# Projection and causal softmax attention in one unrolled block, with Q and K stored from GpSimd's queue

**Trace summary.** One profiled execution on the slowest core, in us unless ns is written; L12 is line 12 of the kernel. 1 busy time (PEld: TensorE's weight loads), 2 busy tenths in 40 slices (PEclk: granted clock), 3 DMA queues, 4 the chain that ended last, 5 costly groups with the idle time before them and its releaser, 6 DMA issues. The chain is left out here.

```text
span 2623.6 us, 38122 instructions
## 1 busy us (share of the span) xinstructions
PE 2384.7 (91%) x13660; PEld 1028.9 (39%) x13660; DVE 1901.9 (72%) x4142; ACT 1440.9 (55%) x2836; POOL 281.1 (11%) x406
## 2 busy tenths in 40 slices
PE   5758989999999999999999999995688989799898
PEld 3333323333333343333333333321344444466455
DVE  3328879999988888998988888820355555688676
ACT  1323546666777777777777777774111111477454
POOL 3220000000000001100000000001111110100353
PEclk9877989999999999999999999997699999899899
DMA  3453310000111000310000000002101010000001
GB/s 101 153 175 88 85 52 21 21 1 11 31 31 26 27 22 21 101 41 11 11 11 11 1 5 5 5 9 70 35 25 48 24 48 0 1 1 1 1 25 41
DMA packets 93676, 91.84 MB, mean 35 GB/s; under 512 B 10417, under 2 KB 80961, under 8 KB 93505
## 3 DMA queue, kind: packets, MB, share of 16 engines
q1 hardware_dynamic: 93504, 89.62, 11.5%
HBM read 55.37 MB, written 33.82 MB: 34 GB/s over the span
## 5 line engine op out<-in xcount | busy, mean ns | idle before, releaser
L740 ACT ACTIVATE pb<-ps 128x512 f32<-128x512 f32 (+3 forms) x2304 | 1088.1, 587 | 515.3 <-PE ps L709 513.3
L762 DVE TENSOR_REDUCE mx<-ps 128x1 f32<-128x512 f32 (+3 forms) x2176 | 1234.2, 636 | 153.7 <-PE ps L675 150.9
L709 PE MATMUL ps<-qb,kb 98*128 98x512 bf16 (+3 forms) x2304 | 797.1, 367 | 26.4 <-DMA qb<-cr 12.9
L675 PE MATMUL ps<-kb,qb 96*128 96x512 bf16 (+3 forms) x2176 | 743.3, 368 | 7.9 <-DVE mx L762 5.1
L724 PE MATMUL ps<-pb,vb 128*32 128x512 f32 (+2 forms) x4608 | 516.3, 566 | 0.4 <-POOL pb L792 0.4
L709 PEld LDWEIGHTS ps<-qb,kb 98*128 98x128 bf16 x2304 | 220.0, 97 | 402.2 <-ACT pb L740 231.3
L675 PEld LDWEIGHTS ps<-kb,qb 96*128 96x128 bf16 x2176 | 204.4, 98 | 353.0 <-DVE mx L762 221.9
L922 PE MATMUL ps<-w_e,xt_c 128*128 128x512 f32 x512 | 237.9, 613 | 21.9 <-ACT xt_c L1036 21.9
L792 POOL TENSOR_SCALAR_AFFINE_SELECT pb<-pb 128x512 f32<-128x512 f32 x128 | 81.2, 635 | 1537.0 <-ACT pb L740 1537.0
L724 PEld LDWEIGHTS ps<-pb,vb 128*32 128x32 f32 x4608 | 120.4, 109 | 233.6 <-issue 142.8
L922 PEld LDWEIGHTS ps<-w_e,xt_c 128*128 128x128 f32 x512 | 96.3, 195 | 136.4 <-issue 105.6
(11 more groups left out here) (257 smaller groups left out, 1879.5 us busy)
## 6 DMA issues: line engine op xcount, KB each, us to landing
kb<-k_parts SPq DMA_DIRECT2D x192, 64.0 KB, 2.8
qb<-q_parts SPq DMA_DIRECT2D x192, 64.0 KB, 2.5
v_ones<-v_a SPq DMA_DIRECT2D x8, 1024.0 KB, 7.0
vb<-v_ones SPq DMA_DIRECT2D x32, 256.0 KB, 3.5
attn_sums<-ob SPq DMA_DIRECT2D x32, 256.0 KB, 2.2
q_parts<-part SPq DMA_DIRECT2D x24, 256.0 KB, 2.5
k_parts<-part SPq DMA_DIRECT2D x24, 256.0 KB, 4.8
x_a<-in_L_attn_x SPq DMA_DIRECT2D x8, 512.0 KB, 4.7
```

The source lines that it names most:

```text
L675: pe.matmul(ps[:, bank, 0:wide], qb[0:KROWS, n % QSLOTS, j, s * P:(s + 1) * P], kb[g % 2][0:KROWS, j, b * T:b * T + wide], start=True, sto ...
L709: pe.matmul(ps[:, u % SSLOTS, o:T], kb[g % 2][0:SROWS, j, c * P:(c + 1) * P], qb[0:SROWS, n % QSLOTS, j, o:T], start=True, stop=True).then ...
L740: act.activation(pb[:, q % PSLOTS, j, o:T], ps[:, u % SSLOTS, o:T], ACT.Exp).then_inc(sem["probs"], 1)
L762: dve.tensor_reduce(mx[:, n % 2, j, s, at:at + 1], ps[:, bank, 0:wide], AX, ALU.max).then_inc(sem["max_used"], 1)
```

**Starting point.**

| | before |
|---|---|
| time, median of 3 runs | 2632.6 us |
| time of the profiled execution | 2625.34 us |
| its span | 2623.6 us |
| TensorE (PE) busy | 2384.7 us, 91% |
| VectorE (DVE) busy | 1901.9 us, 72% |
| ScalarE (ACT) busy | 1440.9 us, 55% |
| GpSimd (POOL) busy | 281.1 us, 11% |
| mean granted clock of TensorE | 0.954 |

**Reference program.**

```python
x = x + _L0_attn_ref(_layernorm(x), Wq, Wk, Wv, Wout)
x = x + _L0_ffn_ref(_layernorm(x), ...)     # 8 experts, the best 2
x = x + _L1_attn_ref(_layernorm(x), ...)    # Nystrom attention
x = x + _L1_ffn_ref(_layernorm(x), ...)

def _L0_attn_ref(x, Wq, Wk, Wv, Wout):
    q, k, v = (jnp.einsum('bld,dhe->blhe', x, W) for W in (Wq, Wk, Wv))
    a = jnp.einsum('bqhd,bkhd->bhqk', q, k) / Dh ** 0.5
    a = jnp.where(tril, a, NEG_INF)
    a = softmax(a, axis=-1)
    o = jnp.einsum('bhqk,bkhd->bqhd', a, v)
    return jnp.einsum('blhe,hed->bld', o, Wout)
```

**Modification.** The stage `project` goes. Its work becomes items of the one order that `attend` follows: `project_order` puts the loads, the normalization, the products ("q", "v"), the transposes ("turn"), the splitting ("rest") and the stores of the 8 tiles in a row. From the third tile on, three units of row maxima of the first four query tiles follow each product. All of it is one unrolled block without barriers, with x, its transpose, the parts and V in two buffers each; these lie in the memory that the exponentials and the second set of K and V use later. The parts of Q and K are sent to memory from GpSimd's queue, V and all loads from SyncE's. After each tile's stores its Q, K and V are loaded again for the first group of heads. Q and K use two banks of the accumulators in turn and V one, where projection had four and two.

```diff
@@ project(): the stage as it was, taken out @@
-def project(nc, io, k, ps, scr):
...
-        step(-1, start=True, products=False, store=False)
-        step(0, start=True, products=True, store=False)
-        with nc.Fori(1, NT - 1) as i:
-            step(i, start=True, products=True, store=True)
-        step(NT - 1, start=False, products=True, store=True)
-        step(NT, start=False, products=False, store=True)
...
+LEAD = 4
+PER_STEP = 3
+HEAD_SCALE = (DH ** -0.5, 1.0)
+def project_order():
+    maxima = [u for u in MAXIMA if u[0] < LEAD]
+    order = [("load", 0), ("load", 1), ("stats", 0), ("apply", 0), ("turn", 0, 0), ("turn", 0, 1), ("stats", 1), ("apply", 1)]
+    done = turned = 0
+    def step(*items):
+        nonlocal done, turned
+        order.extend(items)
+        if items[0][1] < 2:
+            return
+        for u in maxima[done:done + PER_STEP]:
+            order.append((DIAGONAL,) + u[:2] if u[2] == DIAGONAL else ("m",) + u)
+        done += len(maxima[done:done + PER_STEP])
+        if turned < LEAD - 1 and done >= 2 * PER_STEP + sum(u[0] <= turned for u in maxima):
+            order.append(("t", turned))
+            turned += 1
+    for i in range(NT):
+        if i + 2 < NT:
+            order.append(("load", i + 2))
+        step(("q", i, 0))
+        step(("q", i, 1), ("rest", i, 0))
+        step(("v", i, 0), ("rest", i, 1), ("store", i, 0))
+        if i + 1 < NT:
+            order.append(("turn", i + 1, 0))
+        step(("q", i, 2))
+        if i + 2 < NT:
+            order.append(("stats", i + 2))
+        if i + 1 < NT:
+            order.append(("turn", i + 1, 1))
+        step(("q", i, 3), ("rest", i, 2))
+        if i + 2 < NT:
+            order.append(("apply", i + 2))
+        step(("v", i, 1), ("rest", i, 3), ("store", i, 1))
+    for u in maxima[done:]:
+        order.append((DIAGONAL,) + u[:2] if u[2] == DIAGONAL else ("m",) + u)
+    for n in range(turned, LEAD - 1):
+        order.append(("t", n))
+    return order
...
-    order = attend_order()
+    order = project_order() + attend_order()
...
+    VPROJ, XTURN = 2, AV
+    OTHERS = ("load", "stats", "apply", "rest", "store")
...
-                def load_tile(i):
-                    load_k(0, i)
-                    load_q(i)
-                    load_v(0, i)
-                load_tile(0)
-                load_tile(1)
-                sp.wait_ge(sem["ones_b"], 1)
-                load_ones(0)
-                load_tile(2)
+                def load_x(i):
+                    if i >= 2:
+                        sp.wait_ge(sem["xn"], SUB * (i - 1))
+                        sp.wait_ge(sem[f"x_in{i % 2}"], 16 * (i // 2))
+                    sp.dma_start(x[:, i % 2], io["L0_attn_x"].rearrange("o (i s p) d -> (o i) p s d", s=SUB, p=P)[i]).then_inc(sem[f"x_in{i % 2}"], 16)
+                def load_w():
+                    for i, name in enumerate(("L0_attn_Wq", "L0_attn_Wk", "L0_attn_Wv")):
+                        sp.dma_start(w[:, i], io[name].rearrange("(c p) h e -> p c (h e)", p=P)).then_inc(wsem["in_"], 16)
                 for st in order:
                     n = st[1]
-                    if st[0] == "t":
+                    if st[0] == "load":
+                        load_x(n)
+                        if n == 0:
+                            load_w()
+                    elif st == ("store", 0, 0):
+                        sp.wait_ge(sem["ones_b"], 1)
+                        load_ones(0)
+                    elif st[0] == "store" and st[2] == 1:
+                        sp.wait_ge(sem["v"], 2 * n + 2)
+                        sp.dma_start(scr.v.rearrange("(i s p) n -> i p s n", s=SUB, p=P)[n],
+                                     v[:, n % 2].rearrange("p s h e -> p s (h e)")).then_inc(sem["v_out"], 16)
+                        sp.wait_ge(sem[f"q_out{n % 2}"], 48 * (n // 2 + 1))
+                        load_q(n)
+                        sp.wait_ge(sem[f"k_out{n % 2}"], 48 * (n // 2 + 1))
+                        load_k(0, n)
+                        sp.wait_ge(sem["v_out"], 16 * (n + 1))
+                        load_v(0, n)
+                    elif st[0] == "t":
                         send_rows(n)
-                        if n + 3 < NT:
-                            load_tile(n + 3)
                     elif st[0] == "s" and G * CHUNK_NO[st[1:3]] + st[3] == G * LAST_CHUNK[n] + G - 1 and n + QSLOTS < NTL:
...
+                    if st[0] == "q":
+                        i, o = st[1:]
+                        a, c = o // DC, o % DC
+                        if (i, o) == (0, 0):
+                            pe.wait_ge(wsem["in_"], 48)
+                        if o == 0:
+                            pe.wait_ge(sem["xt"], DC * (i + 1))
+                        if 4 * i + o >= 2:
+                            pe.wait_ge(sem["rest"], 4 * i + o - 1)
+                        for ic in range(DC):
+                            mm = pe.matmul(ps[:, o % 2, :], w[:, a, ic, c * P:(c + 1) * P], xt[:, i % 2, ic, :],
+                                           start=(ic == 0), stop=(ic == DC - 1))
+                        mm.then_inc(sem["qk_ps"], 1)
+                        continue
...
+                    if st[0] in OTHERS:
+                        continue
...
+                        elif u == 0:
+                            pe.wait_ge(sem["rest"], 4 * NT)
+                            pe.wait_ge(sem["v"], 2 * NT)
...
-                    if st[0] == "s":
+                    if st[0] == "q":
+                        i, o = st[1:]
+                        a, c = o // DC, o % DC
+                        act.wait_ge(sem["qk_ps"], 4 * i + o + 1)
+                        if i >= 2 and c == 0:
+                            act.wait_ge(sem[f"{'qk'[a]}_out{i % 2}"], 48 * (i // 2))
+                        act.activation(qkp[:, i % 2, a, 0, c, :], ps[:, o % 2, :], ACT.Copy, scale=HEAD_SCALE[a]).then_inc(sem["p1"], 1)
+                    elif st[0] == "rest":
+                        i, o = st[1:]
+                        a, c = o // DC, o % DC
+                        act.wait_ge(sem["rest"], 4 * i + o + 1)
+                        act.activation(qkp[:, i % 2, a, 1, c, :], rest[:, o, :], ACT.Copy).then_inc(sem["p2"], 1)
...
+                    elif st[0] == "s":
                         c, j = st[2:]
                         q = CHUNK_NO[(n, c)]
                         u = G * q + j
                         o = query_offset(n, c)
+                        if u == 0:
+                            act.wait_ge(sem["p3"], 4 * NT)
...
-                for i, u in enumerate(ring):
+                for u in order:
                     n = u[1]
+                    if u[0] == "stats":
+                        dve.wait_ge(sem[f"x_in{n % 2}"], 16 * (n // 2 + 1))
+                        ln_stats(dve, ch, x[:, n % 2], st, mv, sem["var"])
+                        continue
+                    if u[0] == "apply":
+                        if n:
+                            dve.wait_ge(sem["xt_ps"], DC * n)
+                        ln_apply(dve, x[:, n % 2], xn, mv, rstd, sem["rstd"], n + 1, sem["xn"])
+                        continue
+                    if u[0] == "rest":
+                        o = u[2]
+                        a, c = o // DC, o % DC
+                        dve.wait_ge(sem["p1"], 4 * n + o + 1)
+                        if n:
+                            dve.wait_ge(sem["p3"], 4 * (n - 1) + o + 1)
+                        dve.scalar_tensor_tensor(out=rest[:, o, :], in0=ps[:, o % 2, :], scalar=HEAD_SCALE[a],
+                                                 in1=qkp[:, n % 2, a, 0, c, :], op0=ALU.mult, op1=ALU.subtract).then_inc(sem["rest"], 1)
+                        continue
+                    if u not in ring_no:
+                        continue
+                    i = ring_no[u]
...
+                ch = Chain(pool, sem["pool"])
                 pool.memset(onesb[:, :], 1.0).then_inc(sem["ones_b"], 1)
                 pool.wait_ge(sem["ones_b"], 1)
+                def store_parts(i, a):
+                    done = sem[f"{'qk'[a]}_out{i % 2}"]
+                    pool.wait_ge(sem["p3"], 4 * i + 2 * a + 2)
+                    for m in range(3):
+                        pool.dma_start((scr.q, scr.k)[a].rearrange("a (c p) (i n) -> i a p c n", c=DC, n=T)[i, m],
+                                       qkp[:, i % 2, a, m]).then_inc(done, 16)
+
+                pool.memset(v[:, :, :, :, DH:2 * DH].rearrange("p b s h e -> p (b s h) e"), 1.0).then_inc(wsem["ones"], 1)
+                pool.wait_ge(wsem["ones"], 1)
+                for st in order:
+                    if st[0] == "stats":
+                        ln_rstd(pool, ch, mv, rstd, k.neghalf, sem["var"], SUB * (st[1] + 1), sem["rstd"])
+                    elif st[0] == "rest":
+                        i, o = st[1:]
+                        a, c = o // DC, o % DC
+                        pool.wait_ge(sem["p2"], 4 * i + o + 1)
```

(87 more changed lines are left out.)

**Forecast.** TensorE and its waits set the time: 70 us of losses regained, about 30 us of TensorE work moved into slack, less 6, 15 and 28 us, gains about 51 us, giving 2582 us, range 2552 to 2614 us.

**Effect.** The kernel now needs 3.0% less time.

The changed kernel took 2552.8 us (median of 4 runs, 2548.09 to 2556.42) beside 2632.8 us for the kernel before on the same chip: a ratio of 0.970, with a 95% interval of 0.967 to 0.972. It is 80 us faster. The forecast was 51 us, and the time lies at the lower edge of the range of 2552 to 2614 us.

A forecast was written before the change was run, and what follows sets the result against it.

The forecast's parts named there:

- some 70 us are lost where projection hands over to attention: From 180 to 400 us TensorE idles 42 us and slower clocks cost about 28 us more; the change regains these losses.
- projection ends near 188 us, 6 us later than before: End of the fused projection, with 14 us for each of the first two tiles and 20 us for each later one.
- 33 us of maxima follow: Behind the projection, the 52 units of maxima left take VectorE 0.64 us each, 33 us in all.
- A tile was put at 20 us: Tiles 2 to 7 of projection: VectorE has 11.5 us of maxima beside 6.3 us of its own, plus waits of fixed orders.
- about 28 us would stay lost in stalls that remain or arise: An estimated allowance of 28 us, taken off the gain, for stalls that stay or arise.
- the 15 us of idle time behind the projection: While VectorE does the 52 units left after projection, TensorE idles about 15 us, taken off the gain.
- the transfers issued from GpSimd might hold its queue for 4 us each: Strongest way to slower (slower 0.08): six transfers per tile make a tile 30 us, projection end near 280, time about 2674 us.

**Why the prediction was right in direction and 29 us short.**

**The main cause.** About 60 of the 80 us come from 160 units of row maxima that run ahead of the first exponential, 108 of them between the products of the projection, while it waits for other things. The other 20 or so come from the fusion itself. Three numbers show it. With the projection and attention fused but no maxima ahead the kernel took 2614.5 us, 21 us less than the kernel before beside it and 62 us more than the changed one. With these maxima ahead, the stretch from the first exponential to the last takes 1502.5 to 1503.6 us in every kernel that was run; without them it takes 1591.2 to 1594.5 us in every kernel, whatever the projection is. With the maxima ahead but all behind the projection the kernel took 2598.7 us, against 2552.8 us with 108 of them inside it: that placing alone is worth 46 us, or 42 us by the ratios to before of 0.986 and 0.970.

| kernel | time | first exponential | to the last | behind it |
|---|---|---|---|---|
| before | 2632.8 | 217.2 | 1592.0 | 814.4 |
| changed | 2552.8 | 222.8 | 1503.6 | 820.0 |
| fused, no maxima ahead | 2614.5 | 201.3 | 1594.5 | 816.5 |
| the same, x asked for earlier | 2571.6 | 158.8 | 1591.2 | 814.8 |
| fused, all 160 units behind projection | 2598.7 | 274.6 | 1502.5 | 823.2 |
| old projection, 160 units ahead | 2617.2 | 292.1 | 1503.6 | 816.8 |
| changed, stores from SyncE | 2543.5 | 224.2 | 1502.8 | 814.1 |

(us; the three right columns are from the traces and add up to the span of the profiled execution, not to the median time.)

**The range.** The forecast was 2582 us, with 2552 to 2614 us as the range. It holds the measured 2552.8 us by 0.8 us, less than the 8 us between the lowest and the highest of the four runs; that it holds it is luck, the direction is not.

**That some 70 us are lost where projection hands over to attention, in idle time of TensorE and in its clock: right, and some 50 of them came back.** From 180 to 400 us TensorE idled 42 us before and 5.9 us after; its clock there, 0.60, 0.92 and 0.89 in three stretches, became 0.74, 1.00 and 1.00. The prediction named the last stores, a barrier, the reload of Q and K and the first maxima together. The runs part them. Fusing alone ended a wait of 19.8 us for the reloaded Q, and the time from V's last product to the first exponential fell from 38.1 to 19.0 us. But from 190 to 400 us idle time and clock cost 63 us before, still 51 us in the fused kernel without maxima ahead, and 20 us in the changed kernel: most of what came back there came with the maxima.

**That projection ends near 188 us, 6 us later than before, and that 33 us of maxima follow: nearly right.** V's last product starts at 189.2 us, 10 us later than the 179.1 of before, and the first exponential at 222.8 us, where the forecast implied 221. A tile was put at 20 us, as its maxima and its own work on VectorE suggested with room for waits. The reason is partly another: with no maxima at all in it the fused projection is no faster, V's last product starting at 182.3 us. SyncE takes its transfers in order, and the load of each x stood behind the landing and reloading of a whole tile; VectorE waited 64.7 us for x in five waits. With x asked for earlier, and still no maxima ahead, V's products took 103.5 us instead of 147.0 us and the kernel 2571.6 instead of 2614.5 us, 19 us from the changed kernel. So the maxima fill a gap that the change's own order of transfers made. Closing that gap is worth some 40 us where no maxima stand in it; closing it with them in place was not tried.

**That about 28 us would stay lost in stalls that remain or arise: wrong, and this is the term that was mis-sized.** The forecast took it off the gain for stalls that no row showed. Together with the 15 us of idle time behind the projection it left 43 us of the 70 lost. Measured from 180 to 400 us in the changed kernel: 5.9 us of idle time, and 54.1 us busy at a clock of 0.74, worth about 14 us (54.1 x 0.26), so 20 us in all. Those 23 us are most of the 29 us that are missing in the forecast. The rest lies in the other terms, which were estimates too, and isn't told apart. Among the stalls that ended are TensorE's waits for the rows of negated maxima: 12.4 us in three waits before. In the longest, 7.8 us, VectorE had written the rows by 361.9 us, and SyncE, with loads of K and V ahead of them in its order, sent them from 369.88 us. There is none from 180 to 420 us now that the maxima of four tiles are done early. In the fused kernel without maxima ahead such waits were there as before, 14.6 us in four waits from 180 to 420 us.

**That the transfers issued from GpSimd might hold its queue for 4 us each: it did not happen.** 48 issues held it 0.74 us each, 35 us in all. Stored from SyncE's queue instead, the same parts gave 2543.5 us, with the first and last exponential within 1.4 us of where they were; the queue is no part of the gain. The Trainium skill, in "DMA: Bandwidth & Descriptors", section "Issuing engines are not separate DMA queues", says that issuing from several engines saves only the time of the issue on the sequencer; the two traces agree, since the projection ran at the same pace either way (first exponential at 222.8 and 224.2 us).

**What stays open.** The stages behind attention took 814 to 823 us although their code was the same in all kernels; this scatter, 5.6 us between before and after, was not looked into.

**What to carry to other kernels.**

When one stage feeds another, look in the first for an engine that waits, and give it the early work of the second: behind the same fused projection the 160 units put the first exponential off by 73.3 us when they stood alone (201.3 to 274.6 us), and by 21.5 us when 108 of them stood in its gaps (222.8 us). A fusion that only removes barriers may bring little if a queue that works in order has taken the barriers' place; read what the first engine of each tile waits for, and ask for its data before the queue's waits. To forecast such a change, time the steady stretch behind the hand-over and its start separately, and read the stalls that may stay from rows: the allowance that no row showed was the largest error here.

**What the runs showed of the hardware.**

With all 160 units behind the projection, the granted clock of TensorE was half, 0.50 (1.2 GHz), from 204 to 264 us, while VectorE alone set its pace, although the profile shows TensorE busy about 89% of that time (17.8 of 20 us). The busy share hides it; the mean time of a matmul shows it. From 190 to 270 us in that kernel:

```profile
L659 PE MATMUL ps<-kb,qb 96*128 96x512 bf16 (+3 forms) x127 | 62.5, 554 | 6.9 <-DVE mx L799 5.8
```

554 ns a matmul stand against 367 ns over the whole run of the changed kernel. The clock was 1.00 (2.4 GHz) from 284 to 304 us, with the exponentials under way and TensorE busy 19.84 of 20 us. The slow clock had little to cost here, since VectorE was busy over 96% of the stretch.
